# Tiles ordered by batch, result rows handled while tiles run, last batch in halves

## The edit

The second table now lists the later tiles by the batch of their first row, and by expert within a batch: for each of three bounds (rows counted up to batch 1, 2 and 3) VectorE works out, over 128 partitions, one list entry to a partition, and TensorE turns the column into a row. Its parts run in the iterations 0, 1, 2 and 4. The result rows of batches 0 and 1 are loaded ahead of the row load of tile 35, those of batch 2 after the last row load; the nine mixing steps of these batches stand in the last four iterations of VectorE's loop, and ScalarE's queue stores them. The last batch is loaded, mixed and stored in two halves. Buffers for the mix are the old `norms`, one for each batch.

```diff
+        TABLE_AT = (0, 1, 2, 4)
+        LAST_OF = [((b + 1) * T * K2 + E * (P - 1)) // P - 1 for b in range(B)]
+        LAST_OF[0] = LAST_OF[1]
+        mixed = norms[:, :, :, :, :].rearrange("p a b j d -> p (a b) j d")
...
+            def load_y(b):
+
+                for r in range(YR):
+                    sp.wait_ge(scattered[r], 16 * len(range(r, LAST_OF[b] + 1, YR)))
+                parts = 2 if b == B - 1 else 1
+                n = J * K2 // parts
+                for part in range(parts):
+                    at = b * J * K2 + part * n
+                    sp.dma_start(ysb[:, at:at + n], y_v[:, at:at + n]).then_inc(y_loaded[b + part], 16)
...
+                if t == LAST_OF[1] + 1 + XR:
+                    for b in range(2):
+                        load_y(b)
...
-            for r in range(YR):
-                sp.wait_ge(scattered[r], 16 * len(range(r, NT, YR)))
-            for b in range(B):
-                n = J * K2
-                sp.dma_start(ysb[:, b * n:b * n + n], y_v[:, b * n:b * n + n]).then_inc(y_loaded[b], 16)
-            for b in range(B):
-                sp.wait_ge(out_ready, b + 1)
-                sp.dma_start(out_v[:, b], x[:, b]).then_inc(out_stored, 16)
-            sp.wait_ge(out_stored, 16 * B)
+            load_y(2)
+            load_y(B - 1)
+            for n in range(2):
+                sp.wait_ge(out_ready, B + n)
+                half = slice(n * J // 2, (n + 1) * J // 2)
+                sp.dma_start(out_v[:, B - 1, half], x[:, B - 1, half]).then_inc(out_stored, 16)
+            sp.wait_ge(out_stored, 16 * (B + 1))
...
+            nc.gpsimd.iota(part_i[:], pattern=[[0, 1]], base=0, channel_multiplier=1)
+            nc.gpsimd.memset(expert_step[:], 1.0)
+            nc.gpsimd.memset(run_at[:, 3 * E:], float(E * CAP // P))
+            done(nc.gpsimd.iota(first_i[:], pattern=[[0, 3], [CAP // P, E]], base=0, channel_multiplier=0))
+            for at, value in ((E - 1, 1.0 - E), (2 * E - 1, 1.0 - E), (3 * E - 1, 0.0)):
+                nc.gpsimd.memset(expert_step[:, at:at + 1], value)
+            nc.gpsimd.tensor_copy(part_f[:], part_i[:])
+            nc.gpsimd.tensor_copy(tile_base[:], first_i[:])
...
+            for b in range(B - 1):
+                act.wait_ge(out_ready, b + 1)
+                nc.scalar.dma_start(out_v[:, b], x[:, b]).then_inc(out_stored, 16)
...
-                if b == 1:
-                    vec.scalar_tensor_tensor(out=cnt_i[:], in0=ranks[0:1, J], scalar=0.0, in1=base_f[:],
+                if b >= 1:
+                    vec.scalar_tensor_tensor(out=cnt_i[:, b - 1], in0=ranks[:, J], scalar=0.0, in1=base_f[:],
                                              op0=ALU.add, op1=ALU.subtract)
...
-                vec.memset(taken[:, E:E + 1], float(B * T // P))
-                done(vec.tensor_tensor(taken[:, 0:E], room[:], full_f[:], ALU.min))
+                vec.tensor_tensor(bound[:, 0], room[:], full_f[:], ALU.min)
...
             def table_of_tiles(part):
+                flat = lambda t: t.rearrange("p k e -> p (k e)")
                 if part == 0:
-                    done(vec.scalar_tensor_tensor(out=cnt_i[:], in0=total_i[:], scalar=float(P - 1), in1=base_i[:],
-                                                  op0=ALU.add, op1=ALU.subtract))
-                    done(vec.tensor_scalar(tiles_i[:], cnt_i[:], 7, None, ALU.arith_shift_right))
-                    done(vec.tensor_tensor(tiles_f[:], tiles_i[:], taken[:, 0:E], ALU.subtract))
-                    done(vec.tensor_tensor_scan(tiles_to[:], ones[0:1, 0:E], tiles_f[:], 0.0, ALU.mult, ALU.add))
+                    done(vec.tensor_scalar(tiles_i[:], cnt_i[:], float(P - 1), None, ALU.add))
+                    done(vec.tensor_scalar(tiles_i[:], tiles_i[:], 7, None, ALU.arith_shift_right))
+                    done(vec.tensor_copy(bound[:, 1:4], tiles_i[:]))
+                    done(vec.tensor_tensor(runs[:], flat(bound[:, 1:4]), flat(bound[:, 0:3]), ALU.subtract))
                 if part == 1:
-                    done(vec.tensor_tensor(te_cmp[:], iota_f[0:1, 0:LATER].unsqueeze(2).to_broadcast([1, LATER, E]),
-                                           tiles_to[:].unsqueeze(1).to_broadcast([1, LATER, E]), ALU.is_ge))
-                    vec.tensor_tensor(step_f[:], taken[:, 1:E + 1], taken[:, 0:E], ALU.subtract)
-                    done(vec.tensor_reduce(te_f[:], te_cmp[:], AX_X, ALU.add))
-                    done(vec.tensor_tensor(step_f[:], step_f[:], tiles_f[:], ALU.subtract))
+                    done(vec.tensor_tensor_scan(run_to[:], ones[:, 0:3 * E], runs[:], 0.0, ALU.mult, ALU.add))
+                    done(vec.tensor_tensor(runs[:], flat(bound[:, 1:4]), flat(tile_base[:]), ALU.add))
+                    done(vec.tensor_tensor(run_at[:, 0:3 * E], runs[:], run_to[:], ALU.subtract))
+                    done(vec.tensor_tensor(run_step[:], run_at[:, 1:], run_at[:, 0:3 * E], ALU.subtract))
                 if part == 2:
-                    done(vec.tensor_tensor(te_at[:], te_cmp[:], step_f[:].unsqueeze(1).to_broadcast([1, LATER, E]),
-                                           ALU.mult))
-                    done(vec.tensor_reduce(rb_f[:], te_at[:], AX_X, ALU.add))
-                    done(vec.scalar_tensor_tensor(out=rb_f[:], in0=rb_f[:], scalar=taken[:, 0:1],
-                                                  in1=iota_f[0:1, 0:LATER], op0=ALU.add, op1=ALU.add))
+                    done(vec.scalar_tensor_tensor(out=run_step[:], in0=run_step[:], scalar=float(E), in1=expert_step[:],
+                                                  op0=ALU.mult, op1=ALU.add))
+                    vec.tensor_scalar(slot_at[:], run_at[:, 0:1], part_f[:, 0:1], float(E), ALU.add, ALU.mult)
+                    done(vec.scalar_tensor_tensor(out=run_step[:], in0=run_to[:], scalar=part_f[:, 0:1],
+                                                  in1=run_step[:], op0=ALU.is_le, op1=ALU.mult))
+                    done(vec.tensor_reduce(run_sum[:], run_step[:], AX_X, ALU.add))
+                    vec.tensor_tensor(slot_at[:], slot_at[:], run_sum[:], ALU.add).then_inc(slots_ready, 1)
                 if part == 3:
-                    done(vec.tensor_scalar(rb_f[:], rb_f[:], float(P), None, ALU.mult))
-                    done(vec.scalar_tensor_tensor(out=rb_f[:], in0=te_f[:], scalar=float(CAP), in1=rb_f[:],
-                                                  op0=ALU.mult, op1=ALU.add))
-                    vec.tensor_scalar(rb[:], rb_f[:], float(E * CAP), None, ALU.min).then_inc(te_ready, 1)
-                    vec.tensor_scalar(te[:], te_f[:], float(E - 1), float(REC), ALU.min, ALU.mult).then_inc(te_ready, 1)
+                    dve.wait_ge(slots_ps, 1)
+                    done(vec.tensor_copy(slot_i[:], psum[0:1, 3, 0:LATER]))
+                    vec.tensor_scalar(rb_i[:], slot_i[:], 3, None, ALU.arith_shift_right)
+                    done(vec.tensor_scalar(te_i[:], slot_i[:], E - 1, None, ALU.bitwise_and))
+                    vec.tensor_scalar(rb[:], rb_i[:], float(E * CAP // P), float(P), ALU.min, ALU.mult) \
+                        .then_inc(te_ready, 1)
+                    vec.tensor_scalar(te[:], te_i[:], float(REC), None, ALU.mult).then_inc(te_ready, 1)
...
+            def mix_step(b, n, first, last):
+                pair = ysb[:, b * J * K2:(b + 1) * J * K2].rearrange("p (j k) d -> p j k d", k=K2)[:, first:last]
+                to, mine = mixed[:, b, first:last], x[:, b, first:last]
+                if n == 0:
+                    dve.wait_ge(y_loaded[b + (first > 0)], 16)
+                    done(vec.tensor_tensor(to, pair[:, :, 0], pair[:, :, 1], ALU.add))
+                elif n == 1:
+                    g = gb[:, b].unsqueeze(1).to_broadcast([P, last - first, P])
+                    done(vec.tensor_tensor(to, to, g, ALU.mult))
+                else:
+                    vec.tensor_tensor(mine, to, mine, ALU.add).then_inc(out_ready, 1)
+
+            def mix(b, first, last):
+                for n in range(3):
+                    mix_step(b, n, first, last)
+
+            def rest_of_tail(n):
+
+                for at in ((0, 1), (2, 3), (4, 5), (6, 7, 8))[n]:
+                    mix_step(at // 3, at % 3, 0, J)
...
-                if i < 4:
-                    table_of_tiles(i)
-
-            for b in range(B):
-                dve.wait_ge(y_loaded[b], 16)
-                if b >= 2:
-
-                    dve.wait_ge(out_ready, b - 1)
-                pair = ysb[:, b * J * K2:(b + 1) * J * K2].rearrange("p (j k) d -> p j k d", k=K2)
-                done(vec.tensor_tensor(att_of(b), pair[:, :, 0], pair[:, :, 1], ALU.add))
-                done(vec.tensor_tensor(att_of(b), att_of(b), over_j(gb, b), ALU.mult))
-                vec.tensor_tensor(x[:, b], att_of(b), x[:, b], ALU.add).then_inc(out_ready, 1)
+                if i in TABLE_AT:
+                    table_of_tiles(TABLE_AT.index(i))
+                if i >= NT:
+                    rest_of_tail(i - NT)
+
```

(56 more changed lines are left out.)

## What the kernel has to compute

```python
h = _layernorm(x, axis=-1) * (1 + ca) + sa
x = x + ga * _L0_attn_ref(h, ...)
h = _layernorm(x, axis=-1) * (1 + cb) + sb
x = x + gb * _L0_ffn_ref(h, ...)

def _expert_ffn(x, w1, b1, w2, b2, wg, bg, w3, b3):
    z = (x @ w1 + b1) * (x @ w2 + b2)
    s = silu(z @ wg + bg)
    return s @ w3 + b3

logits = h @ gate_w + gate_b
topv, topi = top_k(logits, 2)
out = sum over the two experts of softmax(topv) * _expert_ffn(h, its weights)
```

## Baseline

| | before |
|---|---|
| time, median of 3 | 212.29 us (212.15 to 213.25) |
| profiled execution's own time | 210.82 us |
| its span | 209.0 us |
| TensorE (PE) busy | 160.5 us, 77% |
| VectorE (DVE) busy | 145.8 us, 70% |
| ScalarE (ACT) busy | 121.5 us, 58% |
| GpSimd (POOL) busy | 112.6 us, 54% |
| DMA moved | 22.02 MB |
| share of the chain that ended last | PE 59%, DVE 18%, DMA 6%, POOL 4%, ACT 3% |

### Its profile

One profiled execution on the slowest core, in us unless ns is written; L12 is line 12 of the kernel. 1 busy time (PEld: TensorE's weight loads), 2 busy tenths in 40 slices (PEclk: granted clock), 3 DMA queues, 4 the chain that ended last, 5 costly groups with the idle time before them and its releaser, 6 DMA issues.

```text
span 209.0 us, 4494 instructions
## 1 busy us (share of the span) xinstructions
PE 160.5 (77%) x1040; PEld 139.8 (67%) x1040; DVE 145.8 (70%) x473; ACT 121.5 (58%) x308; POOL 112.6 (54%) x155
## 2 busy tenths in 40 slices
PE   0785998787859535579999999999999999982000
PEld 0564796767759524258999998999999999861000
DVE  2779359489955977189878877788887788821194
ACT  5333583976644144115788887888888888771000
POOL 6062839396887776767545553444555444545000
PEclk9999589699965855557999999999999999998555
DMA  5629999942001112433232212121211210000694
GB/s 170 158 79 299 302 347 277 297 134 95 0 25 53 51 51 62 112 98 110 80 82 63 55 54 54 36 74 43 64 51 52 50 54 28 23 17 10 184 298 122
DMA packets 30489, 22.02 MB, mean 105 GB/s; under 512 B 3175, under 2 KB 29295, under 8 KB 30464
## 3 DMA queue, kind: packets, MB, share of 16 engines
q1 hardware_dynamic: 28192, 17.50, 30.1%
q0 software_dynamic: 2272, 4.24, 6.1%
HBM read 15.85 MB, written 6.34 MB: 106 GB/s over the span
## 4 chain that ended last, share of the span: by engine, by line
PE 59%; DVE 18%; issue 7%; DMA 6%; POOL 4%; ACT 3%; SPq 1%; DVEq 0%; POOLq 0%; ACTq 0%
PE psum L1232 7%; PE psum L1004 6%; PE psum L1084 6%; PE psum L1008 5%; PE psum L1007 5%; PE psum L1221 5%; PE psum L1222 4%; PE psum L1223 4%; PE psum L1202 4%; PE psum L1211 4%; POOL xs_rows L493 4%; DVE mx L866 3%; DVE stats L708 2%; PE psum L1179 2%; DMA raw<-y_rows 2%
## 5 line engine op out<-in xcount | busy, mean ns | idle before, releaser
L509 POOL DMA_INDIRECT y_rows<-y,xg x39 | 45.3, 1161 | 45.7 <-ACT y L678 44.9
L964 DVE TENSOR_TENSOR h2t<-psum,rec 128x512 f32<-128x512 f32 x39 | 27.0, 691 | 16.6 <-PE psum L1008 16.3
L493 POOL DMA_INDIRECT xs_rows<-rows,pos_i x32 | 31.3, 978 | 10.6 <-issue 9.0
L433 POOL TENSOR_TENSOR rec<-raw,rec 128x256 fp32r<-128x256 f32 x32 | 23.6, 771 | 10.2 <-ACT rec L583 10.2
L1221 PE MATMUL psum<-rec,ht_hi 128*128 x78 | 25.8, 331 | 0.3 <-ACT psum L661 0.3
L1232 PE MATMUL psum<-rec,st 128*128 x156 | 23.9, 275 | 0.9 <-DVE y L984 0.9
L1222 PE MATMUL psum<-rec,ht_lo 128*128 x78 | 22.1, 283 | 0.0
L1223 PE MATMUL psum<-rec,ht_hi 128*128 x78 | 22.1, 283 | 0.0
L1232 PEld LDWEIGHTS psum<-rec,st 128*128 128x128 f32 x156 | 20.6, 190 | 1.3 <-issue 1.3
L1004 PE MATMUL psum<-rec,xt 128*128 x39 | 19.6, 503 | 2.4 <-DVE xt L950 1.0
L690 ACT ACTIVATE ht<-psum 128x256 f32<-128x256 f32 x39 | 15.0, 384 | 10.0 <-PE psum L1223 9.9
(11 more groups left out here) (183 smaller groups left out, 399.6 us busy)
## 6 DMA issues: line engine op xcount, KB each, us to landing
xg<-xs_rows SPq DMA_DIRECT2D x39, 65.0 KB, 1.9
raw<-in_L_ffn_w_dram SPq DMA_DIRECT2D x8, 256.0 KB, 4.5
rec<-in_L_ffn_b_dram SPq DMA_DIRECT2D x2, 1024.0 KB, 11.7
raw<-in_L_ffn_wg_dram SPq DMA_DIRECT2D x4, 512.0 KB
raw<-y_rows SPq DMA_DIRECT2D x4, 512.0 KB, 6.2
x<-in_L_attn_x_dram SPq DMA_DIRECT2D x4, 256.0 KB, 4.1
rec<-in_L_ffn_bg_dram SPq DMA_DIRECT2D x1, 1024.0 KB, 10.9
rec<-in_L_ffn_w_dram SPq DMA_DIRECT2D x2, 512.0 KB, 8.7
```

Source lines behind the costliest of these rows:

```text
L433: ins = nc.gpsimd.tensor_tensor(lo[:, e, half], full[:, e, half], hi[:, e, half].bitcast(F32), ALU.subtract)
L493: nc.gpsimd.indirect_dma_start(xs_rows, bass.IndirectOffsetOnAxis(pos_i[:, n:n + 1].bitcast(U32), axis=0), rows[:, b % 2, j, k], None).the ...
L509: nc.gpsimd.indirect_dma_start(y_rows, bass.IndirectOffsetOnAxis(xg[:, t % XR, AT_TO:AT_TO + 1].bitcast(U32), axis=0), y[:, t % YR], None, ...
L964: vec.tensor_tensor(x12[:], psum[:, UP], b12, ALU.add).then_inc(m_x12, 1)
```

## Expected

Bound: an end chain of DMA, VectorE and DMA, TensorE idle. Scatter landed at 194.3, load to 197.1, mixing to 199.7, end at 202.0, 7.0 us earlier than 209.0; predicted 205.4 us from 212.29, range 203.8 to 207.4.

## Measured

Change in run time: -2.8%.

The kernel with the change takes 205.19 us (median of 6, 204.87 to 207.79), the kernel before 212.07 us over its runs on the same chip. The ratio is 0.972, with a 95% interval of 0.966 to 0.977, that is 4.8 to 7.1 us less.

A forecast was written before the change was run, and what follows sets the result against it.

The forecast's parts named there:

- What bounds the end: From the last tile's scatter on, a chain of DMA, VectorE and DMA with TensorE idle, to the end at 209.0 us.
- Mixing and storing what is left: End of the kernel: six half steps at 0.43 us each, 2.6 us in all, and one half-sized store at 2.3 us.
- Delay of the last tiles: VectorE's gaps before the last result tiles: two steps, 1.4 us, in each; last two tiles about 0.6 us later in all.
- Scatter to load: Last scatter issued at 191.55 us, loads start at 193.77 once it lands; with the change, scatter landed at 194.3.
- Last load: Load of half a batch behind the last scatter, sized by a 256 KB load that took 2.67 us at the start.
- New table: Tile table finished one iteration later; a delay of some 2.5 us and a load fit in, so nothing counted.
- The sum: End of the kernel: scatter landed at 194.3, load to 197.1, mixing to 199.7, end at 202.0, 7.0 us earlier than 209.0.
- added counts and constants: Extra constants on GpSimd fall into its idle time early in the run; extra counts on VectorE cost a few tenths at most.

## Looking back

### Why the prediction was right, and where its steps missed

The main cause of the 6.9 us between the medians (212.07 to 205.19) is that three of the four result batches are loaded, mixed and stored before the last load lands: from the first mixing step on what is loaded behind the last scatter to the end, mixing and storing fell from 10.98 us to 4.90. With only the new order kept and the old end put back, the kernel took as long as before (ratio 1.003, 0.998 to 1.008). With three batches overlapped and the last one in one piece, the stretch from the last tile's first VectorE step to the end was 22.12 us against 27.75 with the order alone; the halves took it on to 21.21.

- What bounds the end: forecast was a chain of scatter, load, mixing and store with TensorE idle, from which nine of twelve steps, three loads and three stores can be taken. That is what the trace shows.
- Mixing and storing what is left: forecast 2.6 and 2.3 us, measured 2.59 (200.40 to 202.99) and 2.31 (202.99 to 205.3). The 2.3 was put down without a working; the last half store itself lands 1.8 us after its issue.
- Delay of the last tiles by mixing steps in the loop's last four iterations: forecast 0.6 us, measured 0.40 (9.37 us from the last tile's first VectorE step to the end of its result tile, against 8.97); with these steps moved behind the loop the delay was gone (8.94 us).
- Scatter to load: forecast was no change. This step was missing in the sum: the issue of the last load came 2.70 us after the issue of the last scatter instead of 2.22, because stores of the finished batches run beside the scatter, two of them issued 1.17 and 0.70 us ahead of it. With the three stores left out it was 2.23 us.
- Last load: forecast 2.67 us from a transfer of the same size at the start of the run (2.8 as the sum has it), measured 3.03. It was mis-sized, and not because of the stores: without them it still took 3.20 us to the first step. A part is the source: that transfer at the start took 2.67 us in the trace before, but 2.80 to 2.98 us in the four traces with the new order whose chain begins with it. That a second half is in flight beside the first does not set the two apart, since at the start too another load was issued 0.46 us behind. What makes the rest stays open.
- New table: forecast was no cost, and the loop does not wait for it (ready 13.19 us after the loop's first VectorE step, needed by an iteration that begins at 17.98; the load between them is done about 1.3 us before its tile is turned). But the thirty later iterations of the loop took 72.69 us against 72.22, which the forecast did not have, and the cause of that is open.
- The sum: forecast 7.0 us from the end of the kernel; from the last tile's first step on the trace shows 6.41, that is 6.08 from mixing and storing and 1.22 from the load, less 0.48 for the scatter and 0.40 for the delay, each rounded. The forecast's own times are rounded by up to 0.1 us (212.29 less 7.0 is 205.3, put down as 205.4). Counted from the loop's first VectorE step, 120.40 to 114.27 us, it is 6.1 us. So it is partly luck that the forecast time of 205.4 us lies so near to the median of 205.19: the medians differ by 6.9 us, and the interval of the ratio, 4.8 to 7.1 us, holds 6.1 and 7.0 alike.
- The traced executions differ by only 3.7 us in span, 209.0 to 205.3, since the one after entered the tile loop 2.43 us later. Five traces with the same code ahead of the loop entered it between 89.44 and 92.11 us, and the timed runs of the kernel after, all of one program, spread over 2.9 us, so much of it can be spread. But all five entered it later than the one trace before, by 0.84 us at least, and a price of the added counts and constants (forecast: a few tenths at most) is not told apart from that spread. The times bound it: the kernel with only the new order kept took at most 0.8% longer than the kernel before, about 1.7 us, for table, counts and constants together. What in the attention stage makes an execution early or late stays open.

### What to carry to other kernels

A tail of load, compute and store that waits for all tiles need not be made faster; it can be made to start earlier, if the order in which tiles finish lets whole pieces of the result be complete before the last tile. Look where the freed steps and stores land: here the six steps put ahead of the last result tile delayed it by 0.4 us and two stores issued up to 1.2 us ahead of the last scatter made it 0.5 us longer, while the wait for the last load, 4.9 us of an idle VectorE, could hold those steps: moved there, they ended 0.39 us before the load did. When one trace of before and one of after differ by less than the stage should give, compare the stages by their own length first, and the spans last.

### What was not expected of the hardware

Splitting a load in two shortened the wait for its first half by much less than half: 3.99 us from issue to first use for the whole 512 KB, 3.03 for the first of two halves (256 KB each, the second issued behind it). The Trainium skill, "DMA: Bandwidth & Descriptors", section "Anatomy of one DMA — SWDGE (gpsimd) path", fits a transfer by about 2.0 us plus its bytes at 436 GB/s, for transfers issued from GpSimd; by that the estimate is 3.2 us for 512 KB and 2.6 us for 256 KB. The loads here, issued from the sync engine, took 0.8 and 0.4 us longer than that, but agree in that half the bytes save far less than half the time: 0.96 of 3.99 us here, 0.6 of 3.2 by that estimate.
